# First attention: four row moves a group over 128 partitions, first loads inside the first normalisation, the last row turned by TensorE

## The edit

It has four parts. A group's rows are moved by four transfers, each from 32 partitions of `flat` to all 128 of `probsT`; for that the blocks that VectorE turns take every fourth key. The first pair's weights and tables are loaded within the first normalisation, and the bias row comes from four matmuls on separate 32-row stripes and is copied by ScalarE between its roots. Rows are told apart by tables, and the last row, head 1 of step 127, is turned by TensorE. ScalarE loads the exponent's function table at the start of the block.

```diff
 class Constants(Beside):
...
+        self.emb = held.enter_context(nc.sbuf_tensor("emb", [self.CHUNKS * BUCKETS, L0_HEADS], FP32))
+        self.onehot = held.enter_context(nc.sbuf_tensor("onehot", [self.CHUNKS * BUCKETS, BANK], FP32))
...
     def sync(self, sp):
...
-        sp.dma_start(self.emb[:, :], self.rel_emb).then_inc(self.got_emb, 16)
-        sp.wait_ge(self.vec_copied, 4)
+        for c in range(self.CHUNKS):
+            sp.dma_start(self.emb[c * BUCKETS:(c + 1) * BUCKETS, :], a["L0_attn_rel_emb"]).then_inc(self.got_emb, 16)
+        S.load_weights(sp, 0)
+        sp.wait_ge(self.vec_copied, self.CHUNKS)
         sp.dma_start(S.bias_vec, self.bias_row[:, :]).then_inc(self.vec_stored, 16)
         sp.wait_ge(self.vec_stored, 16)
+        S.load_tables(sp, 0)
     def tensor(self, pe):
...
-            pe.matmul(self.bias_ps[:, c, :], self.emb[:, :], self.onehot[:, c * BANK:(c + 1) * BANK],
+            rows = slice(c * BUCKETS, (c + 1) * BUCKETS)
+            pe.matmul(self.bias_ps[:, c, :], self.emb[rows, :], self.onehot[rows, :],
                       start=True, stop=True).then_inc(self.vec_ready, 1)
-    def vector(self, dve):
-        for c in range(4):
-            dve.wait_ge(self.vec_ready, c + 1)
-            dve.tensor_copy(self.bias_row[:, c * BANK:(c + 1) * BANK], self.bias_ps[:, c, :]).then_inc(self.vec_copied, 1)
+    def after_root(self, act, g):
+        if g < 2:
+            for c in range(2 * g, 2 * g + 2):
+                act.wait_ge(self.vec_ready, c + 1)
+                act.activation(self.bias_row[:, c * BANK:(c + 1) * BANK], self.bias_ps[:, c, :],
+                               ACT.Copy).then_inc(self.vec_copied, 1)
...
 def bias_attention(...):
+    TURN_EVERY = 2
+    LAST_BY_PE = ((STEPS - 1, 1),)
+    def by_pe(m, h):
+        return (m % TURN_EVERY == 0 and h == 0) or (m, h) in LAST_BY_PE
+    def place(m, h):
+        return 2 * h + m % PER_GROUP
...
             def move(G):
-                sp.wait_ge(flat_turned, FLAT_ROWS * (G + 1))
+                steps = range(PER_GROUP * G, PER_GROUP * (G + 1))
+                sp.wait_ge(flat_turned, max(FLAT_ROW[row] for row in FLAT_ROW if row[0] in steps) + 1)
                 if G >= GROUP_RING:
                     sp.wait_ge(pv_done, G - GROUP_RING + 1)
+                places = [place(*row) for row in FLAT_ROW if row[0] in steps]
+                lo, hi = min(places), max(places) + 1
                 for src in range(QUADS):
-                    for dst in range(QUADS):
-                        sp.dma_start(probsT[dst * BLOCK:(dst + 1) * BLOCK, G % GROUP_RING, src, 1:4, :],
-                                     flat[src * BLOCK:(src + 1) * BLOCK, G % FLAT_RING, dst, :, :]).then_inc(moved[G % 2], 16)
-            load(sp, 0)
+                    sp.dma_start(probsT[:, G % GROUP_RING, src, lo:hi, :],
+                                 flat[src * BLOCK:(src + 1) * BLOCK, G % FLAT_RING, :, lo - FIRST_FLAT:hi - FIRST_FLAT, :]
+                                 ).then_inc(moved[G % 2], 16)
...
             for m in range(STEPS):                       # tensor
-                if m % PER_GROUP == 0:
-                    turn_probs(m)
+                if by_pe(m, 0):
+                    turn_probs(m, 0)
...
                     qk(m + LOOK)
+                if by_pe(m, 1):
+                    turn_probs(m, 1)
...
             def turn_flat(m, h):                         # vector
-                if s == 0 and G >= FLAT_RING:
-                    dve.wait_ge(moved[G % 2], 256 * (G // 2))
-                dve.transpose(flat[:, G % FLAT_RING, :, 2 * h + s - 1, :].rearrange("p q (k j) -> p q k j", j=BLOCK),
-                              probs[:, m % RING, h, :].rearrange("p (k q j) -> p q k j", q=QUADS, j=BLOCK)).then_inc(flat_turned, 1)
+                if s == 0 and ((m, 0) not in FLAT_ROW or h == 0) and G >= FLAT_RING:
+                    dve.wait_ge(moved[G % 2], 64 * (G // 2))
+                dve.transpose(flat[:, G % FLAT_RING, :, place(m, h) - FIRST_FLAT, :].rearrange("p q (k j) -> p q k j", j=BLOCK),
+                              probs[:, m % RING, h, :].rearrange("p (k j q) -> p q k j", q=QUADS, j=BLOCK)).then_inc(flat_turned, 1)
...
+            act.preload_act_table_set("exp_and_others")
             for n in range(COPIES):
                 copy_projection(0, n)
```

More of the change, by code:

```diff
@@ L55, in before_group @@
         pass
+    def after_root(self, act, g):
+        pass
     def vector(self, dve):
@@ L60, with __init__ @@
 class Constants(Beside):
-    def __init__(self, nc, S, held, x, rel_emb, bucket_onehot):
-        self.S, self.x, self.rel_emb, self.bucket_onehot = S, x, rel_emb, bucket_onehot
+    CHUNKS = 4
+    def __init__(self, nc, S, held, a):
+        self.S, self.a = S, a
         sem = nc.alloc_semaphore
@@ L66, in __init__ @@
         self.vec_ready, self.vec_copied, self.vec_stored = sem("bias_row_ready"), sem("bias_row_copied"), sem("bias_row_stored")
-        self.emb = held.enter_context(nc.sbuf_tensor("emb", [BUCKETS, L0_HEADS], FP32))
-        self.onehot = held.enter_context(nc.sbuf_tensor("onehot", [BUCKETS, 2 * SEQ], FP32))
+        self.emb = held.enter_context(nc.sbuf_tensor("emb", [self.CHUNKS * BUCKETS, L0_HEADS], FP32))
+        self.onehot = held.enter_context(nc.sbuf_tensor("onehot", [self.CHUNKS * BUCKETS, BANK], FP32))
         self.bias_row = held.enter_context(nc.sbuf_tensor("bias_row", [L0_HEADS, 2 * SEQ], FP32))
@@ L72, in sync @@
     def sync(self, sp):
+        S, a = self.S, self.a
         for b in range(BATCH):
-            sp.dma_start(self.S.X[:, b * TPB:(b + 1) * TPB, :],
-                         self.x[b, :, :].rearrange("(i p) d -> p i d", p=P)).then_inc(self.got_x[b], 16)
-        sp.dma_start(self.onehot[:, :], self.bucket_onehot).then_inc(self.got_emb, 16)
-        sp.dma_start(self.emb[:, :], self.rel_emb).then_inc(self.got_emb, 16)
-        sp.wait_ge(self.vec_copied, 4)
-        sp.dma_start(self.S.bias_vec, self.bias_row[:, :]).then_inc(self.vec_stored, 16)
+            sp.dma_start(S.X[:, b * TPB:(b + 1) * TPB, :],
+                         a["L0_attn_x"][b, :, :].rearrange("(i p) d -> p i d", p=P)).then_inc(self.got_x[b], 16)
+        sp.dma_start(self.onehot[:, :], a["bucket_onehot"]).then_inc(self.got_emb, 16)
+        for c in range(self.CHUNKS):
+            sp.dma_start(self.emb[c * BUCKETS:(c + 1) * BUCKETS, :], a["L0_attn_rel_emb"]).then_inc(self.got_emb, 16)
+        S.load_weights(sp, 0)
+        sp.wait_ge(self.vec_copied, self.CHUNKS)
+        sp.dma_start(S.bias_vec, self.bias_row[:, :]).then_inc(self.vec_stored, 16)
         sp.wait_ge(self.vec_stored, 16)
+        S.load_tables(sp, 0)
     def gpsimd(self, pool):
@@ L89, in tensor @@
     def tensor(self, pe):
-        pe.wait_ge(self.got_emb, 32)
-        for c in range(4):
-            pe.matmul(self.bias_ps[:, c, :], self.emb[:, :], self.onehot[:, c * BANK:(c + 1) * BANK],
+        pe.wait_ge(self.got_emb, 16 + 16 * self.CHUNKS)
+        for c in range(self.CHUNKS):
+            rows = slice(c * BUCKETS, (c + 1) * BUCKETS)
+            pe.matmul(self.bias_ps[:, c, :], self.emb[rows, :], self.onehot[rows, :],
                       start=True, stop=True).then_inc(self.vec_ready, 1)
@@ L161, in _ @@
                 act.activation(std[:, tiles], var[:, tiles], ACT.Sqrt).then_inc(rooted, 1)
+                other.after_root(act, g)
             other.scalar(act)
@@ L188, in bias_attention @@
     PV_LAG = 4
-    FLAT_ROWS = 3
+    TURN_EVERY = 2
+    LAST_BY_PE = ((STEPS - 1, 1),)
     BLOCK = 32
@@ L196, in bias_attention @@
     sem = nc.alloc_semaphore
-    weights_in, tables_in = [sem(f"w_in{i}") for i in range(2)], [sem(f"table_in{i}") for i in range(2)]
+    weights_in, tables_in, W, table = S.weights_in, S.tables_in, S.w_qkv, S.table
     projected, proj_copied = sem("projected"), sem("proj_copied")
@@ L205, in bias_attention @@
     bo_in, bo_added = sem("bo_in"), sem("bo_added")
-    def flat_rows(m, h):
-        return FLAT_ROWS * (m // 2) + (h if m % 2 == 0 else 1 + h + 1)
+    def by_pe(m, h):
+        return (m % TURN_EVERY == 0 and h == 0) or (m, h) in LAST_BY_PE
+    FIRST_FLAT = 1
+    def place(m, h):
+        return 2 * h + m % PER_GROUP
+    ROWS = [(m, h) for m in range(STEPS) for h in range(2)]
+    PE_ROW = {row: n for n, row in enumerate(row for row in ROWS if by_pe(*row))}
+    FLAT_ROW = {row: n for n, row in enumerate(row for row in ROWS if not by_pe(*row))}
     with ExitStack() as held:
-        W = held.enter_context(nc.sbuf_tensor("w_qkv", [P, 2, 3, P], FP32))
-        table = held.enter_context(nc.sbuf_tensor("bias_table", [P, 2, 2, TABLE_W], FP32))
         qT = held.enter_context(nc.sbuf_tensor("qT", [P, BATCH, SEQ], FP32))
@@ L218, in bias_attention @@
         inv = held.enter_context(nc.sbuf_tensor("row_inv", [P, RING, 2], FP32))
-        flat = held.enter_context(nc.sbuf_tensor("flat", [P, FLAT_RING, QUADS, FLAT_ROWS, PER_QUAD], FP32))
```

(68 more changed lines are left out.)

## The computation

```python
# layer 0 attention: 16 heads of 64
xn   = (x - mean) / sqrt(var + 1e-5)
q    = xn @ Wq;  k, v = split(xn @ Wkv, 2)
s    = q @ k.T * 64 ** -0.5 + rel_emb[bucket(j - i)]      # per head, 1024 x 1024
x    = x + softmax(s) @ v @ Wo + bo
# then: x + experts(norm(x)); x + windowed and routed attention(norm(x)); x + fp4 feed-forward(norm(x))
```

## Where the time went without the edit

| what | value |
|---|---|
| median of three runs | 1321.8 us (1321.2 to 1323.83) |
| profiled execution, its own time | 1325.75 us |
| its span | 1323.9 us |
| mean granted TensorE clock over the span | 0.941 |
| busy share: TensorE, VectorE, ScalarE, GpSimd | 88%, 73%, 49%, 45% |
| busy in 360 to 460 us: TensorE, VectorE, ScalarE, GpSimd | 98.42, 83.17, 61.17, 70.20 us |
| busy in 715 to 744 us: TensorE, VectorE | 16.52, 4.46 us |
| moves `probsT<-flat` | 1024 transfers of 96.0 KB, 2.2 us median from issue to landing |

### Profiler output for the unedited kernel

The page is one execution under the profiler, slowest core; times in us unless marked ns, Lnnn a source line. Parts: engine busy times, 40 slices in busy tenths (PEclk is TensorE's granted clock), DMA queues, the critical chain, the costliest instruction groups (busy, mean ns, idle before and its releaser), DMA issues. The chain is left out here.

```text
span 1323.9 us, 20879 instructions
## 1 busy us (share of the span) xinstructions
PE 1171.0 (88%) x7014; PEld 704.6 (53%) x7014; DVE 964.3 (73%) x2117; ACT 650.6 (49%) x1294; POOL 600.9 (45%) x349
## 2 busy tenths in 40 slices
PE   6799999999999999999997599999589998786475
PEld 2345555555555555555454456666456666665344
DVE  3788788888888788887885354444557778856996
ACT  2666566666666566656653122222257777222221
POOL 1776676777677676766774000000033453201243
PEclk9999999999999999999998689999679999896697
DMA  5466676766767667676656100000100000100000
GB/s 152 119 145 151 175 183 159 185 171 174 184 158 185 165 173 185 158 182 177 151 145 152 48 13 12 25 12 13 33 19 2 1 3 1 50 33 0 0 8 24
DMA packets 80698, 129.93 MB, mean 98 GB/s; under 512 B 23350, under 2 KB 46486, under 8 KB 80550
## 3 DMA queue, kind: packets, MB, share of 16 engines
q1 hardware_dynamic: 69366, 115.69, 34.1%
q10 hardware_dynamic: 11232, 12.98, 4.0%
HBM read 26.70 MB, written 1.23 MB: 21 GB/s over the span
## 5 line engine op out<-in xcount | busy, mean ns | idle before, releaser
L443 POOL TENSOR_TENSOR probs<-probs,row_inv 128x1024 f32<-128x1024 f32 x256 | 479.5, 1894 | 201.1 <-DVE row_inv L397 201.1
L451 ACT ACTIVATE probs<-probs,neg_max 128x1024 f32<-128x1024 f32 x256 | 293.6, 1148 | 258.6 <-DVE neg_max L393 258.6
L393 DVE CUSTOM_DVE_ANT_0 probs<-scores,bias_table 128x1024 f32<-128x1024 f32 x256 | 300.9, 1210 | 27.3 <-PE scores L283 26.3
L283 PE MATMUL scores<-kT,qT 64*128 64x512 f32 x1024 | 256.1, 619 | 15.7 <-DVE neg_max L393 15.4
L349 PE MATMUL out_ps<-probsT,v 128*64 128x256 f32 x2048 | 252.4, 389 | 15.3 <-issue 8.2
L403 DVE STREAM_TRANSPOSE flat<-probs 128x1024 f32<-128x1024 f32 x192 | 234.0, 1230 | 18.9 <-DMA probsT<-flat 12.2
L349 PEld LDWEIGHTS out_ps<-probsT,v 128*64 128x64 f32 x2048 | 139.3, 138 | 165.0 <-issue 84.1
L283 PEld LDWEIGHTS scores<-kT,qT 64*128 64x128 f32 x1024 | 88.7, 187 | 133.6 <-issue 71.0
L561 PE MATMUL hidden_ps<-XT,w 128*128 128x512 f32 x256 | 118.4, 606 | 0.5 <-DVE hidden L631 0.5
L756 POOL TENSOR_TENSOR l_probs_n<-l_probs,l_inv 128x1024 f32<-128x1024 f32 x32 | 60.6, 1894 | 104.5 <-DVE l_inv L882 104.5
L593 ACT ACTIVATE silu<-hidden_ps 128x512 f32<-128x512 f32 x64 | 38.2, 597 | 128.9 <-PE hidden_ps L561 128.9
(11 more groups left out here) (269 smaller groups left out, 1497.7 us busy)
## 6 DMA issues: line engine op xcount, KB each, us to landing
probsT<-flat SPq DMA_DIRECT2D x1024, 96.0 KB, 2.2
bias_table<-bias_vec ACTq DMA_DIRECT2D x60, 192.0 KB, 3.5
bias_table<-bias_vec SPq DMA_DIRECT2D x4, 960.0 KB, 8.1
w<-in_L_ffn_w SPq DMA_DIRECT2D x16, 128.0 KB, 2.1
X<-in_L_attn_x SPq DMA_DIRECT2D x2, 512.0 KB, 5.5
w2s<-in_L_ffn_w SPq DMA_DIRECT2D x8, 128.0 KB, 2.2
slotT<-rank_dram SPq DMA_DIRECT2D x2, 512.0 KB
out<-X SPq DMA_DIRECT2D x4, 256.0 KB, 2.3
```

The source lines that it names most:

```text
L283: last = pe.matmul(scores[:, h, half * BANK:(half + 1) * BANK], qT[h * DH:(h + 1) * DH, b, t * P:(t + 1) * P], kT[h * DH:(h + 1) * DH, b, ...
L393: dve.tensor_tensor_reduce(probs[:, m % RING, h, :], scores[:, h, :], table[:, parity, h, t * P:t * P + SEQ], -1.0, 3e38, ALU.add, ALU.min ...
L443: pool.tensor_tensor(probs[:, m % RING, h, :], probs[:, m % RING, h, :], inv[:, m % RING, h:h + 1].broadcast_to([P, SEQ]), ALU.mult).then_ ...
L451: act.activation(probs[:, m % RING, h, :], probs[:, m % RING, h, :], ACT.Exp, bias=neg_max[:, m % RING, h:h + 1], scale=-1.0, accum_out=su ...
```

## Measured

The edit cost 8.6% of the run time.

The changed kernel took 1434.99 us (median of 4 runs, 1433.22 to 1437.67) against 1321.59 us for the kernel before on the same chip: ratio 1.0856, 95% interval 1.0832 to 1.088. It is 113 us slower.

The account below looks back on a forecast made before the run. The prediction took TensorE to set the pace in the long middle of the first attention. Its terms, 4 + 9 + 3 + 1 = 17 us, taken from 1321.8 us gave about 1305 us, range 1295 to 1314.

Parts of the forecast that it names:

- the first one: Middle of the first attention: every matmul and transpose but the last row's is kept, so only gaps can return.
- strongest way to the slower side: Middle of first attention: strided reads double the transposes' 1230 ns, VectorE needs about 118 us, near 1440 us; slower 0.08.
- Middle: Long middle of the first attention: 4 us back, about a third of VectorE's 12.2 us of waits for moves.
- End: End of first attention: TensorE's waits of 5.27 and 4.84 us go, less 1.1 for last row's transposes: 9.0 us.
- Start: Start of the kernel: about 3 us from first weights already landed, 1 us from bias copies leaving VectorE's queue.

## Looking back

### Why the prediction was wrong

The prediction was 1305 us, range 1295 to 1314, with a chance of 0.89 for faster. The kernel went from 1321.6 to 1435.0 us.

**The main cause is the read pattern of VectorE's block transposes.** To let one transfer spread 32 partitions over 128, the change takes every fourth key of a row into a block, so float32 elements are read 16 bytes apart. A transpose of 128 x 1024 then takes 2077 ns instead of 1230, and there are 191 of them on VectorE, most of whose idle time was not free to take them. With that read pattern put alone into the kernel before, the time rose from 1326.9 to 1446.3 us (ratio 1.0897). With reads in order put back alone into the changed kernel, it was 1301.1 us (ratio 0.9805 to the kernel before on the same chip); that kernel's rows meet the wrong rows of `v`, so only its time counts. With the four wide moves put alone into the kernel before, transposes stayed at 1231 ns and the time fell to 1307.8 us. Both ways the stride carries the whole loss.

**The step that failed** is the first one, on the middle of the attention: that every matmul and transpose is kept, so that only gaps can change. Their number and shape were kept, not their price. The sum left that price at nothing added, and no row of the kernel before held a transpose that reads with a stride, so the price was open. It was 2077 ns for 1230, and it turned an expected gain of 17 us into a loss of 113. The prediction did name the strided read as its strongest way to the slower side, with 1230 ns doubled and a time near 1440 us, and gave slower only 0.08. The mechanism it named there is the one that came. An open price on an engine that is busy 83.17 of 100 us deserved far more than 0.08.

**That the 1440 us came near the measured 1435 is luck**: errors of that step offset each other. The factor was 1.69 and not 2, and the 17 us that the rest was to give back were left out. Against these, the step let the added work fill all of VectorE's idle time first. With 1.69 in the same working VectorE would need about 107 us for each 100 us, and the stretch of 660 us would grow by some 48 us. It grew by far more, as most of the idle time could not be filled.

The size can be followed. The middle of the attention, from the first bias addition to the last transpose, took 673.6 us with reads in order and 806.3 us with the stride, 133 us more. Over it VectorE's busy time, overlapping records counted once, grew from 567.5 to 720.9 us, by 153 us. Its idle time shrank only from 106.1 to 85.4 us, by 21 us. The reason stands in what it waited for: 84.7 us of the idle time with reads in order, and 84.6 us with the stride, were waits of the reciprocals for the exponents of their own step. Longer transposes did not shorten these waits. Only the rest, 21.4 us, was free to take work, and 20.7 of it were taken. What was left over came onto the path, where TensorE waited 114.2 us for the row maxima (in 760 us) instead of 4.4 (in 640 us).

The Trainium skill has the rule, on the page Advanced Engine Details and Errata, section "SBUF Cachelines": lines of 16 bytes, and at least two accesses to one line to hide the memory's latency. By that rule a distance of four float32 is slow and one of two is free. The runs agree: 2078 ns every fourth element, 1232 ns every second, 1231 ns in order. They show the price of the distance; that lines are the reason, no run here shows by itself, and none reads at 12 bytes.

**The other terms of the sum**, as the changed kernel with reads in order showed them. The spans are of single executions, and the kernel before alone took 1321.6 us in one measurement and 1326.9 in the other, so they are good to a few us:

- Middle: 4 us were counted, about a third of the 12.2 us that VectorE waited for moves. 11.0 us came (684.6 to 673.6), nearly all of that wait. With only the four wide moves put into the kernel before, 10.2 us came. TensorE was busy for all of 360 to 460 us with reads in order, against 98.42 us before.
- End: 9.0 us were counted, from two waits of 5.27 and 4.84 us less 1.1 us for the last row's transposes. 10.7 us came with reads in order (26.7 to 16.0) and 9.0 us in the changed kernel. That the last equals the forecast is luck. The waits fell from 10.1 to 0.8 us in the changed kernel. The two last groups, which ran in part at a granted clock of 0.50 before and at 1.00 after, fell from 10.9 to 7.1 us, a gain of 3.8 that no term held. And the other work of TensorE behind the last block transpose grew by 4.1 us, from 0.8 to 5.0, part of it at a granted clock of 0.50. The issues were mis-sized too: one was put at 0.64 us as before, but in the middle the wide ones took a median of 1.29 us with reads in order and 1.93 us in the changed kernel, with 6.7 us from issue to landing in place of 2.2. The four wide moves alone still left 4.88 us before the last group. That gap was gone where TensorE turned the last row too, so that VectorE turned one row fewer and the last moves carried 256 KB, landing after 4.2 to 4.3 us; the last row by TensorE was not tried alone.
- Start: 3 us for the weights and 1 us for the bias copies were counted. 4.5 us came, 4.9 in the changed kernel. The weights gave the 3: from the first transfers behind the barrier to the first projection it was 3.0 us before (20.02 to 22.98) and nothing after. The barrier itself came 1.9 us earlier, at 18.12 us, against 1 us counted. ScalarE did make VectorE wait for a root, 1.24 us, but the bias matmuls ended 5.1 us earlier, after 1.90 us instead of 7.00.

So the sum for the rest of the change, 17 us, was too small: without the stride the kernel is 25.8 us faster than the kernel before on the same chip. Why the middle gave nearly the full 12.2 us and not a third was not tried apart; the traces show that TensorE's gaps before the score and value matmuls, 9.9 and 5.2 us in 660 us before, are 4.6 and 0 us in 640 us with reads in order.

### What to carry to other kernels

When a change keeps an instruction's count and shape but alters its access pattern, price the pattern by itself before anything else is summed, above all on an engine whose idle share is small. Multiply the added duration by the count, and compare it not with all of the engine's idle time but with what is left of it after the waits inside its own chain of work: here 85 of 106 us of idle time were such waits and took up nothing. Float32 reads at 8 bytes' distance were free here and at 16 bytes they cost 69%, so a layout that spreads keys over partitions is worth seeking with elements at most 8 bytes apart, or with the permutation on another side; neither was tried. At a stage's end, read the granted clock behind each wait as well as the wait: the two groups cost 10.9 us for 7.1 beside their waits of 10.1.

### What the runs showed of the hardware

- A VectorE block transpose of 128 x 1024 float32 took 1231 ns reading in order, 1232 ns reading every second element and 2078 ns reading every fourth; reading every fourth it took 2.02 to 2.06 us also before the first move was issued.
- Moves from 32 to 128 partitions of 384 KB took 6.7 us from issue to landing and 1.3 to 1.9 us to issue; those from 32 to 32 partitions of 96 KB took 2.2 us and 0.59 us. Four wide ones still served a group better than 16 narrow ones: alone they brought the kernel before from 1326.9 to 1307.8 us.
- Four products of 32 rows x 512 columns took 7.00 us when all used the same 32 rows and 1.90 us when each used its own stripe of 32 rows, with eight matmul instructions in both traces.
- After TensorE had stood 5.27 us its granted clock was 0.50 for 3.7 us, and 32 matmuls of 128 x 256 took 5.55 us; 64 of them at 1.00 took 7.13 us.
